# A router on raw tokens in four column tiles, and ScalarE making the rows and sums, in a two-layer attention and mixture-of-experts kernel

## The chip, the cores and the metric

The kernel runs on one core of a Trainium2 chip. The metric is the time of one execution in microseconds of device time. The core's engines are TensorE (PE; its weight loads are PEld), VectorE (DVE), ScalarE (ACT), GpSimd (POOL) and SyncE (SP, which issues most transfers); each works through its own list of instructions in order and waits on semaphores.

## The reference, cut to what matters

Two layers of cross attention and feed-forward on 2048 tokens of 256 values. The change touches the last feed-forward, a mixture of 8 experts of which each token takes 2:

```python
x = x + _L1_xattn_ref(_layernorm(x), ctx_1024, ctx_1024, mask, ...)
x = x + _L1_ffn_ref(_layernorm(x), norm_scale, w_router, w_up, w_down)

def _L1_ffn_ref(x, norm_scale, w_router, w_up, w_down):
    skip = x
    xn = rms_norm(x, norm_scale)
    scores = xn @ w_router.T
    scores_topk, idx = jax.lax.top_k(scores, 2)
    weights = softmax(scores_topk)
    u, gate = split(xn @ w_up[expert].T)
    out = sum over the two experts of weights * ((u * silu(gate)) @ w_down[expert].T)
    return out + skip
```

Three things are wanted from a token x here: its layer norm (the skip, added to the residual x), the layer norm after the RMS norm (the row that the experts read), and the eight scores.

## The kernel before, in words

There is no scheduler: each engine's list is written out by hand, and the order in the code is the order of work on that engine. The 2048 tokens lie in `x_res` as 16 tiles (T = 16) of 128 tokens. Attention works over 4 blocks of 512 queries (QB = 4). TensorE makes scores (L691) and weighted values (L704), ScalarE the exponentials (L1057), VectorE normalises a group of heads (`group`, L1347 to L1361), and `out_projection` (L708) adds a token tile by way of VectorE's `add_tile` (L1339: the add L1341, then the statistics of the tile, L1343). The last four tiles' projections come behind the last group, at the end of `fast_attention`.

Then `moe`. VectorE makes mean and variance of each token (`moments`, L1293), ScalarE a square root, VectorE the layer norm of all 16 tiles into `xr` (L1447), statistics of `xr` for the RMS norm (L1291), a second square root, and stages each tile; TensorE turns the staged tiles in eight pairs (`turn_tokens`, L646), ScalarE copies each pair to `xnT`, scaled by the norm's weights (L1046, L1047). The router is 32 products, each with 128 tokens as the stationary operand and 8 columns moving (L825), into one bank that VectorE copies (L1526). Meanwhile VectorE makes the sum x + LN(x) (L1627) and the scaled rows (L1628) in two operations over all tiles.

`route` (L1517) on VectorE finds each token's two experts, ScalarE gives one exponential for the weights (L1121), TensorE counts tokens per expert (L830, L831), VectorE works out the place of each token and expert pair among 39 tiles of 128 slots (NT = 39), one expert to a tile, and TensorE multiplies one-hot tables (L835) to give for each slot its token row (`from_row`) and its output row. GpSimd then gathers each tile's rows from the stored table `x_dram` (L525). A second table product, the weights' table (`weight_table`, L854, 32 matmuls), gives each slot's weight. For each of the 39 tiles: `turn_slots` (L847), a scaled copy by ScalarE (L1127), `up_gate` (L863), SiLU, a product, `turn_h` (L872), `down` (L880), a weighted copy (L1137) and an indirect add into `out` (L531). Which expert a tile has is read by TensorE's sequencer from `expert_of` (L842).

SyncE's tail issues the experts' weights when the last tile is added (8 MB of `w_up`, 4 MB of `w_down`), then, when VectorE has made them, the sums to `out` and the rows to `x_dram`:

```python
            sp.wait_ge(sem("tile_added1"), T + 1)
            sp.dma_start(wuT, a["w_up"]).then_inc(sem("experts_loaded"), 16)
            sp.dma_start(wdT, a["w_down"]).then_inc(sem("experts_loaded"), 16)
```

## Time and profile before

| | |
|---|---|
| median of 3 runs | 1520.0 us (1519.51 to 1521.44) |
| profiled execution: own time | 1517.97 us |
| profiled execution: span | 1516.0 us |
| busy share of PE, DVE, ACT, POOL | 86%, 42%, 66%, 10% |
| mean granted TensorE clock | 0.92 |

The span runs from the first to the last instruction of the profiled execution; its own time is 1.97 us longer. Shares are averages over the whole span. Times in the rows below are microseconds from the start of the span; the granted clock is a share of 2.4 GHz.

### The profile page before, as it was taken

To read this page: it belongs to the slowest core of one execution; us is meant where nothing else is said; L and a number is where in the kernel's file an instruction comes from. 1 tells how busy PE (TensorE), PEld (TensorE's weight loads), DVE (VectorE), ACT (ScalarE), POOL (GpSimd) and SP (SyncE) were. 2 spreads that over 40 slices of the span, in tenths; PEclk is the share of its full clock that TensorE was granted. 3 is DMA by queue.
4 is the path that set the end of the run, shared out by engine and by line. 5 is a ranking of instruction groups with operands and counts; after the bars stand their busy time and mean duration, and the time that the engine had idled before them with its cause. 6 is when DMAs were issued, how large, how long until landed. Compare 5 with 4: busy or idle time off the path is not lost.

```text
span 1516.0 us, 29397 instructions
## 1 busy us (share of the span) xinstructions
PE 1299.2 (86%) x12342; PEld 586.9 (39%) x12343; DVE 633.4 (42%) x939; ACT 1006.9 (66%) x1245; POOL 155.0 (10%) x135
## 2 busy tenths in 40 slices
PE   7759999999999599624768999999999555999996
PEld 4423333333333244313632333333333143666664
DVE  4454554344443554577662231323323475222221
ACT  4549999999999133672057999999999321222221
POOL 1040000000000000110031000000000001444442
PEclk9879999999999699756988999999999757999998
DMA  7663232131211000103033010010000280222222
GB/s 272 226 239 102 76 93 75 56 110 45 67 47 32 1 1 1 45 0 129 11 133 126 2 45 2 2 45 2 2 2 2 111 338 18 42 48 42 48 42 32
DMA packets 45667, 102.71 MB, mean 68 GB/s; under 512 B 3705, under 2 KB 27897, under 8 KB 44346
## 3 DMA queue, kind: packets, MB, share of 16 engines
q1 hardware_dynamic: 37608, 89.60, 16.9%
q0 software_dynamic: 7648, 10.55, 4.2%
q8 instruction: 95, 1.56, 0.4%
q10 hardware_dynamic: 290, 0.79, 0.1%
q14 instruction: 26, 0.21, 0.0%
HBM read 66.58 MB, written 34.66 MB: 67 GB/s over the span
## 4 chain that ended last, share of the span: by engine, by line
PE 81%; DVE 8%; ACT 5%; DMA 2%; issue 2%; POOL 1%; DVEq 0%; POOLq 0%; SPq 0%; ACTq 0%
PE ps L691 26%; PE ps L704 23%; PE ps L863 9%; PE ps L799 6%; PE ps L880 4%; PE ps L817 3%; PE ps L718 2%; PE ps L577 2%; DMA arena<-stack_q 1%; PE ps L872 1%; PE ps L620 1%; DVE arena L1498 1%; PE ps L646 1%; PE ps L825 1%; DVE ln_st L1291 1%
## 5 line engine op out<-in xcount | busy, mean ns | idle before, releaser
L1057 ACT ACTIVATE streams<-ps 128x1024 f32<-128x1024 f32 x832 | 765.6, 1262 | 9.3 <-PE ps L691 8.5
L691 PE MATMUL ps<-arena 99*32 99x512 bf16 x6656 | 465.6, 383 | 14.3 <-DMA arena<-stack_q 14.1
L704 PE MATMUL ps<-streams,arena 128*32 128x512 f32 x3328 | 430.8, 593 | 1.0 <-ACT streams L1057 1.0
L691 PEld LDWEIGHTS ps<-arena 99*32 99x32 bf16 x6656 | 153.2, 96 | 420.8 <-ACT streams L1057 222.0
L863 PE MATMUL ps<-arena,streams 128*128 x312 | 140.5, 593 | 1.7 <-ACT streams L1127 1.7
L1352 DVE COPY streams<-ps 128x512 f32<-128x512 f32 x32 | 22.1, 692 | 276.5 <-PE ps L704 276.5
L704 PEld LDWEIGHTS ps<-streams,arena 128*32 128x32 f32 x3328 | 101.1, 111 | 88.1 <-ACT streams L1057 2.8
L1355 DVE RECIPROCAL streams<-streams 128x512 f32<-128x512 f32 x32 | 107.3, 3353 | 1.1
L1635 DVE TENSOR_TENSOR streams<-ps,streams 128x512 f32<-128x512 f32 x39 | 27.0, 692 | 174.5 <-ACT streams L1143 174.5
L1143 ACT ACTIVATE streams<-ps 128x512 f32<-128x512 f32 x39 | 23.3, 597 | 114.0 <-PE ps L863 114.0
L799 PE MATMUL ps<-streams 128*128 128x512 f32 x192 | 85.8, 608 | 3.0 <-ACT streams L1076 3.0
L863 PEld LDWEIGHTS ps<-arena,streams 128*128 128x128 f32 x312 | 59.1, 190 | 60.0 <-issue 58.1
L1341 DVE TENSOR_TENSOR x_res<-x_res,ps 128x256 f32<-128x256 f32 x32 | 13.4, 419 | 153.1 <-PE ps L718 153.0
L531 POOL DMA_INDIRECT out<-w_in x39 | 61.4, 1574 | 131.1 <-ACT w_in L1137 128.2
L880 PE MATMUL ps<-arena,w_in 128*128 x312 | 73.7, 380 | 0.3 <-ACT w_in L1137 0.3
L1087 ACT COPY arena<-ps 128x512 f32<-128x512 f32 x48 | 28.1, 585 | 60.4 <-PE ps L799 60.4
L508 POOL TENSOR_SCALAR streams<-streams 128x2048 f32<-128x2048 f32 x6 | 11.3, 1891 | 551.8 <-ACT streams L1107 551.8
L1334 DVE TENSOR_REDUCE mask_min<-stage 128x1 f32<-128x801 int32 (+1 forms) x32 | 31.6, 986 | 74.7 <-DMA stage<-in_mask_Bx1xSxS_if 74.3
L880 PEld LDWEIGHTS ps<-arena,w_in 128*128 128x128 f32 x312 | 56.3, 190 | 6.6 <-issue 0.5
L799 PEld LDWEIGHTS ps<-streams 128*128 128x128 f32 x192 | 37.1, 195 | 49.5 <-issue 45.4
L1137 ACT ACTIVATE w_in<-ps,w_in 128x256 f32<-128x256 f32 x39 | 18.5, 473 | 55.9 <-PE ps L880 55.9
L1473 DVE TENSOR_REDUCE amax<-arena 128x1 f32<-128x512 f32 x48 | 32.9, 686 | 51.4 <-ACT arena L1087 51.4
(238 smaller groups left out, 1148.4 us busy)
## 6 DMA issues: line engine op xcount, KB each, us to landing
arena<-stack_q SPq DMA_DIRECT2D x8, 1584.0 KB
arena<-stack_k SPq DMA_DIRECT2D x8, 1287.0 KB
stage<-in_mask_Bx1xSxS_if SPq DMA_DIRECT2D x16, 400.5 KB, 3.2
stage<-in_mask_Bx1xSxS_if SPq DMA_DIRECT2D x16, 400.0 KB, 3.1
stack_q<-w_ffn SPq DMA_DIRECT2D x8, 768.0 KB, 3.9
stack_q<-w_ffn SPq DMA_DIRECT2D x8, 512.0 KB, 4.7
arena<-in_w_down SPq DMA_DIRECT2D x1, 4096.0 KB, 32.9
stack_k<-w_ffn SPq DMA_DIRECT2D x4, 624.0 KB, 3.2
```

Source lines behind the costliest of these rows:

```text
L531: nc.gpsimd.indirect_dma_start(out[:, :], bass.IndirectOffsetOnAxis(to_row[:, j:j + 1], 0), y_nat[j % 2], None, compute_op=ALU.add).then_i ...
L577: last = mm(ps[:, b * DC + j, 0:width], weights[:, c, P * j:P * j + P], src[:, c, blk * width:blk * width + width], start=c == 0, stop=c = ...
L691: last = mm(ps[32 * c:32 * c + 32, 2 * b + i, :], k_stack[0:STACK + NPART, blk, h, at:at + 32], q_ring[0:STACK + NPART, qb % 2, h, :], sta ...
L704: last = mm(ps[32 * i:32 * i + 32, 6 + g % 2, :], v_aug[:, k, g // 2 * 4 + i, g % 2 * DK:g % 2 * DK + 32], ring[:, (2 * t + i // 2) % RING ...
L799: last = mm(ps[:, u % 4, :], w[:, c, P * r:P * r + P], xnT[:, c, tb * QW:tb * QW + QW], start=c == 0, stop=c == DC - 1)
L817: last = mm(ps[:, k % 4, 0:D], gate[:, r, at:at + P], wdownT[:, r, :], start=r == 0, stop=r == RC - 1)
L863: last = mm(ps[:, 2 * b + m, :], xsT[b][:, c, :], wuT[:, e, c, HID * m:HID * m + HID].rearrange("p a n -> p (a n)"), start=c == 0, stop=c ...
L880: last = mm(ps[:, 6 + b, 0:D], hT[b][:, r, :], wdT[:, e, r, :].rearrange("p a n -> p (a n)"), start=r == 0, stop=r == 3)
L1057: nc.scalar.activation(ring[:, n % RING, :], ps[:, 2 * (n % 3):2 * (n % 3) + 2, :].rearrange("p b n -> p (b n)"), ACT.Exp, scale=DK ** -0. ...
L1334: v.tensor_reduce(mask_min[:, ds(n, 1)], piece_i[:, 0:size], AX.X, ALU.min, apply_absolute_value=True).then_inc(sem("mask_seen"), 1)
L1355: step(v.reciprocal(heads_sum, heads_sum))
L1473: v.tensor_reduce(amax[:, m, tb * RC + r:tb * RC + r + 1], (up, gate)[m][:, r, tb * QW:tb * QW + QW], AX.X, ALU.max, apply_absolute_value= ...
```

## The change

TensorE no longer turns normalised tokens but the raw ones in `x_res`. The router is linear, so that layer norm and RMS norm can be put in behind it: score = (x W) r - mean r (sum of W), where W is the router scaled by the norm's weights and r one number per token made from the variance alone. The four blocks of 512 tokens are the moving operand and W, 32 columns wide (8 used), the stationary one, each block in its own 32 columns of the array. The logits are copied out and turned back by four transposes. These steps stand inside the attention's branch: 12 tiles are turned before the last four projections, 4 behind them. ScalarE makes the sixteen rows and the sixteen sums, one tile each, with a per-token scale and bias. The two blocks of VectorE's operations behind the one-hot tables change places. The weights' table goes from ahead of the first up products to behind them. The experts' weights are issued in three transfers: 2 MB when the third query block's scores are done, 8 MB and 2 MB when the last weighted product is done. The rows are stored ahead of the sums. The slow attention's branch gets the same steps.

```diff
+        var2 = sb("var2", [P, 2, T])
+        rstd2 = sb("rstd2", [P, 2, T])
+        shift2 = sb("shift2", [P, 2, T])
+        wr_scaled = sb("wr_scaled", [P, DC, 32])
...
-        wdT = region(E * DC * 2 * HID, E * 4 * D).rearrange("p (e r n) -> p e r n", e=E, r=4)
+        wdT = region(Q0, E * 4 * D).rearrange("p (e r n) -> p e r n", e=E, r=4)
...
+            def load_up():
+                sp.dma_start(wuT, a["w_up"]).then_inc(sem("up_loaded"), 16)
+
+            def load_down(half):
+                e = slice(E // 2 * half, E // 2 * half + E // 2)
+                sp.dma_start(wdT[:, e, :, :], a["w_down"][:, e]).then_inc(sem("down_loaded"), 16)
...
+                if l:
+                    sp.wait_ge(sem("scores_done1"), (QB - 1) * UNITS)
+                    load_down(0)
+                    sp.wait_ge(sem("heads_done1"), QB * HG * KT)
+                    load_up()
+                    load_down(1)
...
-            sp.wait_ge(sem("tile_added1"), T + 1)
-            sp.dma_start(wuT, a["w_up"]).then_inc(sem("experts_loaded"), 16)
-            sp.dma_start(wdT, a["w_down"]).then_inc(sem("experts_loaded"), 16)
...
-            sp.wait_ge(sem("rows_made"), 1)
+            sp.wait_ge(sem("rows_made"), T)
+            sp.dma_start(rows(x_dram), xr).then_inc(sem("rows_stored"), 16)
+            sp.wait_ge(sem("rows_made"), 2 * T)
             sp.dma_start(rows(out[0:S]), x_res[:, :, :]).then_inc(sem("out_stored"), 16)
             sp.dma_start(out[S:S + P], x_res[:, 0, :]).then_inc(sem("out_stored"), 16)
-            sp.wait_ge(sem("rows_made"), 2)
-            sp.dma_start(rows(x_dram), xr).then_inc(sem("rows_stored"), 16)
...
+            def turn_raw(n):
+
+                pe.wait_ge(sem("tile_added1"), 2 * n + 3)
+                if n >= 4:
+                    pe.wait_ge(sem("tokens_copied"), 3 * T // 2 + n - 1)
+                for c in range(DC):
+                    for k in range(2):
+                        last = tr(ps[:, n % 4, (2 * c + k) * P:(2 * c + k + 1) * P], x_res[:, 2 * n + k, P * c:P * c + P], ident[:, :])
+                last.then_inc(sem("tokens_turned"), 1)
+
+            def router():
+
+                for c in range(DC):
+                    last = mm(ps[:, 4, 0:E], const("ones"), wr_scaled[:, c, 0:E], start=c == 0, stop=c == DC - 1)
+                last.then_inc(sem("routed"), 1)
+                pe.wait_ge(sem("tokens_copied"), 2 * T + 2)
+                for c in range(DC):
+                    for g in range(QB):
+                        last = mm(ps[32 * g:32 * g + 32, 5, :], wr_scaled[:, c, :], xnT[:, c, QW * g:QW * g + QW], start=c == 0, stop=c == DC - 1)
+                last.then_inc(sem("routed"), 1)
+                pe.wait_ge(sem("tokens_copied"), 2 * T + 3)
+                for k in range(TB):
+                    last = tr(ps[:, 0, P * k:P * k + P], logits[:, P * k:P * k + P], ident[:, :])
+                last.then_inc(sem("routed"), 1)
...
                 weighted(steps - 1)
+                if l:
+                    for n in range((T - TB) // 2):
+                        turn_raw(n)
                 for n in range(S // P - TB, S // P):
                     out_projection(n)
+                if l:
+                    for n in range((T - TB) // 2, T // 2):
+                        turn_raw(n)
+                    router()
...
-                turn_tokens("f1")
-                pe.wait_ge(sem("tokens_copied"), 4 * T // 2 + 2)
-                for t in range(T):
-                    for c in range(DC):
-                        last = mm(ps[:, 5, E * t:E * t + E], xnT[:, c, P * t:P * t + P], wrT[:, c, :], start=c == 0, stop=c == DC - 1)
-                last.then_inc(sem("routed"), 1)
...
-                pe.wait_ge(sem("experts_loaded"), 32)
-                pe.wait_ge(sem("placed"), 1)
+                pe.wait_ge(sem("up_loaded"), 16)
                 pe.wait_ge(sem("slots_known"), 1)
...
+                    if isinstance(j, int) and j == 0:
+                        weight_table()
+                        pe.wait_ge(sem("down_loaded"), 32)
...
                 turn_slots(0, 1)
-                weight_table()
+                pe.wait_ge(sem("placed"), 1)
...
+                for n in range(T // 2):
+                    act.wait_ge(sem("tokens_turned"), 3 * T // 2 + n + 3)
+                    nc.scalar.copy(xnT[:, :, 2 * P * n:2 * P * n + 2 * P], ps[:, n % 4, :].rearrange("p (c n) -> p c n", c=DC)).then_inc(sem("tokens_copied"), 1)
+                    if n == 5:
+                        nc.scalar.activation(ln_std[:, 0:1], const("ones")[:, 0:1], ACT.Sqrt).then_inc(sem("squared"), 1)
+                act.wait_ge(sem("var_done"), NORM["f1"] + 1)
+                nc.scalar.activation(var2[:, :, :], var2[:, :, :], ACT.Sqrt).then_inc(sem("std_done"), 1)
+
+                act.wait_ge(sem("routed"), 2)
+                nc.scalar.copy(logits, ps[:, 5, :]).then_inc(sem("tokens_copied"), 1)
+                act.wait_ge(sem("var_done"), NORM["f1"] + 2)
+
+                def normal(i, to, t):
+                    nc.scalar.activation(to[:, t, :], x_res[:, t, :], ACT.Identity, scale=rstd2[:, i, t:t + 1],
+                                         bias=shift2[:, i, t:t + 1]).then_inc(sem("rows_made"), 1)
+
+                for t in range(T // 2 + 2):
+                    normal(1, xr, t)
                 act.wait_ge(sem("top2_found"), 1)
                 nc.scalar.activation(top1[:, 3, :], top1[:, 2, :], ACT.Exp).then_inc(sem("top2_exp"), 1)
+                for t in range(T // 2 + 2, T):
+                    normal(1, xr, t)
+                act.wait_ge(sem("rows_made"), T)
+                for t in range(T):
+                    normal(0, x_res, t)
...
+            v.memset(wr_scaled[:, :, :], 0.0).then_inc(sem("sums_made"), 1)
+            dve.wait_ge(sem("sums_made"), 3 + 2 * DC)
+            for c in range(DC):
+                v.tensor_scalar(wr_scaled[:, c, 0:E], wrT[:, c, :], ns_col[:, c:c + 1], None, ALU.mult).then_inc(sem("sums_made"), 1)
...
-                step(v.tensor_copy(sc, ps[:, 5, 0:T * E].rearrange("p (t e) -> p t e", t=T)))
+                step(v.tensor_tensor(eq, ps[:, 4, 0:E].unsqueeze(1).to_broadcast([P, T, E]), wide(shift2[:, 1, :]), ALU.mult))
+                dve.wait_ge(sem("routed"), 3)
+                step(v.tensor_tensor(sc.rearrange("p (g k) e -> p g k e", g=QB), ps[:, 0, :].rearrange("p (k g e) -> p g k e", k=TB, g=QB)[:, :, :, 0:E],
+                                     wide(scale).rearrange("p (g k) e -> p g k e", g=QB), ALU.mult))
+                step(v.tensor_tensor(sc, sc, eq, ALU.add))
...
-                moments(x_res, LN_EPS, "f1")
-                normalise_all("f1", xr)
-                moments(xr, RMS_EPS, "rms", raw=True)
-                stage_tokens("f1", lambda dst, i: v.tensor_scalar(dst, token(xr, i), ln_rstd[:, ds(i, 1)], None, ALU.mult))
-                dve.wait_ge(sem("staged"), 4 * T)
-                v.tensor_tensor(x_res[:, :, :], x_res[:, :, :], xr, ALU.add).then_inc(sem("rows_made"), 1)
-                v.tensor_tensor(xr, xr, ln_rstd[:, :].unsqueeze(2).to_broadcast([P, T, D]), ALU.mult).then_inc(sem("rows_made"), 1)
-                route()
+                dve.wait_ge(sem("stats_done"), (NORM["f1"] + 1) * T)
+                st = ln_st
+                step.count(v.tensor_tensor(ln_a[:, :], st[:, :, 1], st[:, :, 4], ALU.add))
+                step.count(v.tensor_tensor(ln_d[:, :], st[:, :, 1], st[:, :, 4], ALU.subtract))
+                step(v.tensor_tensor(ln_var[:, :], st[:, :, 2], st[:, :, 5], ALU.add))
+                step.count(v.tensor_scalar(ln_mean[:, :], ln_a[:, :], 0.5, None, ALU.mult))
+                step.count(v.tensor_tensor(ln_d[:, :], ln_d[:, :], ln_d[:, :], ALU.mult))
+                step(v.tensor_scalar(ln_var[:, :], ln_var[:, :], 1.0 / D, None, ALU.mult))
+                step(v.scalar_tensor_tensor(ln_var[:, :], ln_d[:, :], 0.25, ln_var[:, :], ALU.mult, ALU.add))
+                step.count(v.tensor_scalar(var2[:, 0, :], ln_var[:, :], LN_EPS, None, ALU.add))
+                step(v.tensor_scalar(var2[:, 1, :], ln_var[:, :], 1.0 + RMS_EPS, RMS_EPS * LN_EPS, ALU.mult, ALU.add))
+                dve.sem_inc(sem("var_done"), 1)
+                dve.wait_ge(sem("std_done"), NORM["f1"] + 1)
+                step(v.reciprocal(rstd2[:, :, :], var2[:, :, :]))
+                step(v.scalar_tensor_tensor(shift2[:, :, :], rstd2[:, :, :], -1.0, ln_mean[:, :].unsqueeze(1).to_broadcast([P, 2, T]), ALU.mult, ALU.mult))
+                step(v.tensor_scalar(rstd2[:, 0, :], rstd2[:, 0, :], 1.0, None, ALU.add))
+                dve.sem_inc(sem("var_done"), 1)
+                route(rstd2[:, 1, :])
```

**TensorE**, at the end of the second attention's fast branch and in `moe`. Names: `wo_pad` is the output projection's weight, `consts` holds the identity, `top` the choices, `w_ffn` the rows. Before, the projections, then (behind the slow branch's code, not shown) two loops' bodies of transposes from `stage`, the router, and the tables:

```order
L718 MATMUL ps<-wo_pad,streams 32x256 x32
...
L646 MATMUL ps<-consts,stage 128x128 x4
...
L825 MATMUL ps<-consts,streams 128x8 x32
L830 MATMUL ps<-top,w_ffn 128x128
L831 MATMUL ps<-top,w_ffn 128x128
L835 MATMUL ps<-streams 128x78 x32
L847 MATMUL ps<-consts,streams 128x128 x2
L854 MATMUL ps<-w_ffn,streams 128x117 x32
L842 TENSOR_LOAD w_in
```

Now, in the same place (`wr_scaled` is W, `stage` holds the logits):

```order
L686 MATMUL ps<-consts,x_res 128x128 x24
L764 MATMUL ps<-wo_pad,streams 32x256 x32
L686 MATMUL ps<-consts,x_res 128x128 x8
L692 MATMUL ps<-wr_scaled,consts 128x8 x2
L697 MATMUL ps<-streams,wr_scaled 32x512 x8
L701 MATMUL ps<-consts,stage 128x128 x4
...
L886 MATMUL ps<-streams 128x78 x32
L897 MATMUL ps<-consts,streams 128x128 x2
L892 TENSOR_LOAD w_in
```

Twenty-four transposes moved ahead of the projections, the router's 32 products of 8 columns became 8 of 512, and the weights' table (L904 now) no longer stands between the first turn of slots and the first expert number.

**ScalarE**, from the end of the second attention to the first slots. Names: `streams` on the left is the turned tokens, `var` the two variances, `w_ffn` the rows, `x_res` the sums.

```order
L1168 ACT_TABLE_LOAD
L1168 COPY streams<-ps 128x2x256 x6
L1170 ACT_TABLE_LOAD
L1170 ACTIVATE ln_std<-consts 128x1
L1168 COPY streams<-ps 128x2x256 x2
L1172 ACTIVATE var<-var 128x32
L1175 COPY stage<-ps 128x512
L1179 ACTIVATE w_ffn<-x_res,shift,rstd 128x256 x10
L1185 ACT_TABLE_LOAD
L1185 ACTIVATE top<-top 128x16
L1179 ACTIVATE w_ffn<-x_res,shift,rstd 128x256 x6
L1179 ACTIVATE x_res<-x_res,shift,rstd 128x256 x16
```

Before, two square roots, sixteen copies and the exponential stood here; now the exponential (`top`) stands behind ten of the sixteen rows, and all 32 rows and sums ahead of the first slots' copy.

## Rows read from the trace of the kernel before

**Rows 1.** The page: chain by engine; a costly group (busy, mean ns of one).

```profile
PE 81%; DVE 8%; ACT 5%; DMA 2%; issue 2%; POOL 1%; DVEq 0%; POOLq 0%; SPq 0%; ACTq 0%
...
L1087 ACT COPY arena<-ps 128x512 f32<-128x512 f32 x48 | 28.1, 585 | 60.4 <-PE ps L799 60.4
```

**Rows 2.** Chain in order of time, 1195 to 1282: start us, us, what.

```profile
1195.93 5.38 PE ps L718 x48
...
1202.22 0.41 DVE x_res L1341
...
1229.24 11.50 PE ps L825 x64
1240.76 0.30 DVE top L1526
...
1264.98 0.20 DVE w_in L1610
...
1269.34 0.66 PE ps L847 x2
1270.00 3.04 PE ps L854 x32
...
1277.82 3.71 PE ps L863 x8
```

**Rows 3.** Timeline: start us, us, engine, line, operation [idle before, releaser].

```profile
1180.83 1.04 PE L718 MATMUL ps<-wo_pad,streams 128*32 128x256 f32 x16
...
1182.02 0.42 DVE L1341 TENSOR_TENSOR x_res<-x_res,ps 128x256 f32<-128x256 f32 x1 [10.18 <-PE ps L718]
...
1188.39 1.07 PE L704 MATMUL ps<-streams,arena 128*32 128x512 f32 x8 [0.48 <-ACT streams L1057]
...
1224.98 0.67 PE L646 MATMUL ps<-consts,stage 128*128 128x128 f32 x4 [0.17 <-ACT streams L1047]
```

**Rows 4.** Windows: length, busy of PE, PEld, DVE, ACT, POOL, PEclk, DMA share.

```profile
1191.00:1192.00 1.00, 0.00 (x0) 0.00 (x0) 0.99 (x1) 0.00 (x0) 0.00 (x0) 0.50 0.00 0
...
1201.00:1202.00 1.00, 1.00 (x20) 0.39 (x12) 0.63 (x2) 0.00 (x0) 0.00 (x0) 0.95 0.06 16
...
1225.00:1226.00 1.00, 0.80 (x5) 0.56 (x6) 0.78 (x3) 1.00 (x3) 0.00 (x0) 1.00 0.76 328
...
1272.00:1273.00 1.00, 1.00 (x13) 1.00 (x12) 0.00 (x0) 0.00 (x0) 0.61 (x1) 0.61 0.48 131
```

**Rows 5.** Timeline of the routing, VectorE and TensorE.

```profile
1244.87 0.18 DVE L1539 TENSOR_TENSOR top<-top 128x16 f32<-128x16 f32 x1
...
1245.83 0.17 DVE L1544 TENSOR_TENSOR top<-top 128x16 f32<-128x16 f32 x1
...
1246.69 0.29 DVE L1559 COPY top<-ps 128x128 f32<-128x128 f32 x1 [0.69 <-PE ps L831]
...
1261.62 0.70 PE L835 MATMUL ps<-streams 128*128 128x78 bf16 x8 [0.44 <-DVE streams L1587]
...
1263.57 0.20 DVE L1604 COPY w_in<-ps 128x39 f32<-128x39 f32 x1
```

**Rows 6.** Timeline of ScalarE, end of the tokens' copies.

```profile
1228.72 0.47 ACT L1047 ACTIVATE streams<-ps,consts 128x256 f32 x1
1229.20 1.28 ACT L1121 ACT_TABLE_LOAD   x1
```

**Rows 7.** DMA issues: KB each, us from issue to landing.

```profile
arena<-in_w_down SPq DMA_DIRECT2D x1, 4096.0 KB, 32.9
...
x_rows<-w_ffn SPq DMA_DIRECT2D x1, 2048.0 KB, 11.0
...
arena<-in_w_up SPq DMA_DIRECT2D x1, 23.1
```

**Rows 8.** Line L525, the 39 gathers, us to landing.

```profile
DMA to landing us min/median/max: 2.7/2.8/4.7
```

**Rows 9.** Timeline of the start.

```profile
8.96 5.17 PE L577 MATMUL ps<-streams,w_in 128*128 128x416 f32 x8 [8.96 <-DMA streams<-in_ctxT]
```

48 lines of the change are left out of this document (24 added, 24 removed).

## The prediction

> **What bounds the kernel now.** I read the page's chain first: TensorE carries 81% of it, VectorE 8% and ScalarE 5% [rows 1], and most of TensorE's share is attention and expert products that the change doesn't touch. So the chain in order of time comes next, between the end of the second attention and the first expert products [rows 2]. The reader is to see there a stretch of about 67 us that is one file of waits: the last token tile is added at 1202.63 (1202.22 + 0.41), the scores lie in SBUF at 1241.06 (1240.76 + 0.30), the slots are known at 1265.18 (1264.98 + 0.20), the first gathered slots are turned at 1269.34, the weights' table runs from 1270.00, and the second tile's up products start at 1277.82. From there on both kernels do the same work, so 1277.82 is where I compare. Between 1202.63 and 1241.06 lie two normalisations on VectorE, eight pairs of transposes and the router's 64 records of 11.50 us. Then the clock: the windows show TensorE's granted clock at 0.50 (1.2 GHz) in 1191 to 1192, when it has nothing to do, 0.95 in 1201 to 1202, 1.00 (2.4 GHz) in 1225 to 1226 and on its way up again only in 1272 to 1273 [rows 4], so that most of these short bursts run at 1.2 GHz: two transposes cost 0.66 us there [rows 2], four cost 0.67 us at the full clock [rows 3].
>
> **From the last tile to the scores.** The change turns raw tokens, so the twelve tiles already added (the twelfth at 1182.44 [rows 3]) are turned and copied between the last weighted product (1188.39 + 1.07 = 1189.46 [rows 3]) and the last output projections at 1195.93, while TensorE idled for VectorE's last group [rows 2]. Six copies of 0.585 us [rows 1] end near 1194, with 2 us to spare; if that cover went, each late copy would push the projections by 0.6 us. What is left after the last add: the last pair's four transposes, one copy, eight router products in four column tiles, the copy of the logits, four transposes and two VectorE operations of 0.30 us each, with 0.7 us for six handovers (one from TensorE to VectorE took 0.15: 1180.83 + 1.04 to 1182.02 [rows 3]). No row shows the router's new products; the nearest is the weighted one, eight records (four products of 512 columns, side by side) in 1.07 us at the full clock [rows 3], so two such rounds are 2.14 us at 2.4 GHz and 4.28 at 1.2.
> At 2.4 GHz: 0.67 + 0.59 + 2.14 + 0.59 + 0.67 + 0.60 + 0.70 = 6.0 us. At 1.2 GHz: 1.32 + 0.59 + 4.28 + 0.59 + 1.32 + 0.60 + 0.70 = 9.4 us.
> The last add itself depends on the clock too. A tile's projection is 1.04 us at the full clock [rows 3], against 5.38 us for three tiles here [rows 2]; then VectorE's add and statistics (0.87 us a tile) set the pace and the last add ends near 1195.93 + 1.04 + 0.15 + 3 x 0.87 + 0.42 = 1200.2. So the scores are ready between 1200.2 + 6.0 = 1206.2 and 1202.63 + 9.4 = 1212.0. I take 1207.6, nearer the fast end: transposes paced by copies had the clock at 1.00 by 1225 in this trace [rows 4], and the new ones start straight behind a stretch at full clock. **Gain 1241.06 - 1207.6 = 33.5 us (29 to 35).** VectorE's moments, the square root and three short operations (about 2.7 us behind the last add) run beside the turn and the router, 5 us and more; uncovered they would cost their excess only.
>
> **From the scores to the slots.** One operation becomes two (counted above); the picks and sums stay. The block of small operations for the expert numbers and the weights' parts moves behind the slots' numbers. VectorE started reading the slot sums at 1263.57 and can now do so when TensorE's last burst ends, 1261.62 + 0.70 and a handover of 0.1, 1262.42 [rows 5]: **gain 1.15 us**. What that block releases (the expert number, needed 4 us later) is late by 1 us and still early.
> The Exp now stands in ScalarE's line behind ten rows. A row's nearest price is 0.47 us [rows 6]; with two per-token operands instead of one I allow 0.49 start to start. From the end of the logits' copy: ten rows 4.9 and the table 1.28 [rows 6], so 6.2; the top two are found 0.7 to 1.1 for the transposes, 0.6 for the two operations and 1245.05 - 1241.06 = 4.0 [rows 5] for the picks later, 5.3 to 5.9 with the handovers. So Exp is 0.3 to 0.9 us late; before, VectorE was done with its weights at 1246.00 and waited for the counts until 1246.69 [rows 5], a slack of 0.69. **Loss 0.1 us (0 to 0.3).**
> In the trace the table's load follows the row before it at once and ends after 1.28 us: 1228.72 + 0.47, then 1229.20 [rows 6]. The Trainium skill, "ScalarE: Activation LUTs", section "What ACT_TABLE_LOAD costs", adds a drain of about 1.38 us to each switch and speaks against this place; by it the Exp would be 1.7 to 2.3 us late and the term a loss of 1.0 to 1.6, the sum about 1.3 us less. I keep the row.
>
> **Rows, stores and the gather.** The six rows behind the Exp end near 1216, so the table of rows (2 MB) is issued then. It stands in one queue behind the expert weights, now issued when the last weighted product ends, near 1189.7: before, 8 MB landed 23.1 us after issue and 12 MB 32.9 [rows 7], so 10 MB take about 28, until 1218; the first 2 MB, into the free query slot near 1094, lie under attention. The same store landed 11.0 us after its issue, with another ahead of it [rows 7], so the rows land by 1229. Slots are known at 1207.6 + (1265.18 - 1241.06) - 1.15 + 0.1 = 1230.7, so the store is hidden by about 2 us or more; beyond that it costs one for one. The weights are needed only at 1235. The output stores follow at about 1224 and may share the engines with the first gathers, which landed in 2.7 to 4.7 us [rows 8]: **loss 0.4 us (0 to 4)**; ScalarE's other sixteen rows end near 1224, eleven before it must copy slots.
>
> **First tile.** Before: turn 0.66, table 3.04, up products, a turn and a wait for its copies: 1269.34 to 1277.82, 8.5 us [rows 2]. Now the first up products start about 0.8 us behind the turn (the copies, uncovered) and the table fills the later wait. With the clock rising as far behind the first turn as before (in 1272 to 1273 [rows 4]): 0.66 + 0.8, then the up products, 3.4 us at full speed, of which the first 2.0 us pass at half, so 4.4; a turn of 0.2, and the table at 2.4 GHz, half of 3.04: 7.6. All at 2.4 GHz gives 6.5, all at 1.2 GHz 12. I take **0 (from +2 to -3.5)**, since when the clock rises is not mine to choose.
> At the start, VectorE gets three small operations near 5.5; TensorE waits for a transfer until 8.96 [rows 9], which hides them by 3 us. A later start would cost its excess.
>
> **Sum.** 33.5 + 1.15 - 0.1 - 0.4 + 0 = 34.1 us. The profiled execution took 1517.97 us with a span of 1516.0; it would take 1483.9. The runs' median is 1520.0, 2.0 above it, so I forecast 1486.0.
>
> **Rivals.**
> The stores take the chain's place: if the weights' 10 MB take a third longer beside the work of 1190 to 1218, or the rows are late, the table of rows lands near 1236 and the gather waits about 6 us: 34 - 6 = 28, 1492. For it speaks the thin margin of about 2 us, against it that 12 MB needed only 32.9 us under VectorE's normalisations [rows 7]. The Trainium skill, "DMA: Bandwidth & Descriptors", section "Issuing engines are not separate DMA queues", has all queues interleave on the same 16 engines, so the gathers get no lane of their own either; no row here shows a gather beside a store. Chance 0.15.
> The clock stays at 1.2 GHz through projections, router and first products: scores at 1212.0 (4.4 less) and 3.5 lost in the first tile: 34.1 - 7.9 = 26, 1494. For it: 0.50 at 1191, and a rise only in 1272 to 1273 [rows 4]. Chance 0.12.
> Hidden anyway: were the expert weights the bound, only their earlier start (1202.6 to 1189.7) would show, 13 us at most, or nothing. They landed at 1226 and 1236, 33 us before use. Chance 0.02, half of it with no gain.
> Slower: ScalarE's 32 rows stand ahead of its first slot copy. They start near 1206.2 (1207.6 less 0.67, 0.60 and a handover); the copy could start at 1270.00 [rows 2], so they decide from (1270 - 1206.2 - 1.5) / 32 = 1.95 us a row; at 2.1 the time would be 1525. The row's 0.47 us speaks against it. Chance 0.03.
> More than 37 us gained, at full clock throughout: 1482, chance 0.03. The forecast, with its own range 1483 to 1490, has the remaining 0.65.
>
> **What follows.** 0.2% (3 us) is about what a measurement of this kernel can tell. Faster: 0.65 + 0.15 + 0.12 + 0.03 + 0.01 = 0.96; within: 0.01; slower: 0.03. The range 1482 to 1494 takes in the first two rivals.
>
> **What would show it.** After: copies of twelve tiles in 1190 to 1195; projections nearer 3.5 than 6 us; router products of 2 to 4 us; scores in SBUF at 1206 to 1210; a first gather at 1229 to 1236 whose last releaser is VectorE; no wait of ScalarE's rows on the path; from the second up products on, the old pace. A first gather released by the rows' store, a turn of slots more than 4 us behind its gather, or scores beyond 1212 would make the number wrong.

## The result, and the profile after

The changed kernel takes 1485.22 us (median of 4 runs, 1484.61 to 1486.74) against 1519.76 us before (4 runs): a ratio of 0.9772, with a 95% interval of 0.9755 to 0.9789. The profiled execution took 1484.61 us with a span of 1482.3. The page's chain by engine answers to [rows 1]:

```profile
PE 82%; DVE 7%; ACT 4%; DMA 3%; issue 2%; POOL 1%; DVEq 0%; POOLq 0%; SPq 0%; ACTq 0%
```

The bound is the same; what shrank is the file of waits. Its chain in order of time (start us, us, what), against [rows 2]:

```profile
1194.44 6.34 PE ps L764 x64
...
1202.67 1.97 PE ps L697 x16
...
1206.39 0.30 DVE top L1598
...
1210.67 0.21 DVE top L1612
1210.89 0.87 issue
1211.76 0.76 PE ps L881 x2
...
1230.15 0.19 DVE w_in L1669
...
1231.20 2.92 DMA streams<-x_rows,w_in
...
1234.26 0.68 PE ps L897 x2
...
1235.72 6.25 PE ps L913 x8
...
1242.19 1.73 PE ps L904 x32
1243.92 3.51 PE ps L913 x8
```

L764 is the projection, L697 the router, L1598 the last operation on the scores, L1612 the mask of the chosen experts, L881 the product that counts the choices, L1669 the slots' numbers, L897 the turn of the first slots, L913 the up products, L904 the weights' table. No row of a router with 64 small products and no VectorE normalisation is left. Two rows are longer than their like before: 0.87 us of "issue" ahead of L881, where TensorE waits for nothing that the profile shows (0.14 ahead of the same product before), and up products of 6.25 us where those behind them take 3.5.

The same engines in the timeline (idle time before and its releaser in brackets), first the last weighted product (L750) and the tiles' turns (L686), then from the last add (L1414) on, at the end the second up products; it answers to [rows 3, 5, 6]:

```profile
1186.87 1.07 PE L750 MATMUL ps<-streams,arena 128*32 128x512 f32 x8 [0.48 <-ACT streams L1106]
...
1187.87 2.84 PE L686 MATMUL ps<-consts,x_res 128*128 128x128 f32 x24
...
1188.56 3.03 ACT L1168 COPY streams<-ps 128x512 f32<-128x512 f32 x6 [0.44 <-PE ps L686]
...
1200.86 0.42 DVE L1414 TENSOR_TENSOR x_res<-x_res,ps 128x256 f32<-128x256 f32 x1
...
1204.66 0.59 ACT L1175 COPY stage<-ps 128x512 f32<-128x512 f32 x1 [1.31 <-PE ps L697]
1205.14 5.02 ACT L1179 ACTIVATE w_ffn<-x_res,shift,rstd 128x256 f32<-128x256 f32 x10
...
1210.18 1.28 ACT L1185 ACT_TABLE_LOAD   x1
...
1210.59 0.29 DVE L1612 TENSOR_TENSOR top<-top 128x128 f32<-128x128 f32 x1
1211.48 0.22 ACT L1185 ACTIVATE top<-top 128x16 f32<-128x16 f32 x1
...
1211.72 0.17 DVE L1614 TENSOR_SCALAR top<-top 128x16 f32<-128x16 f32 x1 [0.85 <-ACT top L1185]
...
1211.76 0.76 PE L881 MATMUL ps<-top,w_ffn 128*128 128x128 f32 x2 [5.81 <-DVE top L1612]
...
1213.06 0.29 DVE L1631 COPY top<-ps 128x128 f32<-128x128 f32 x1 [0.67 <-PE ps L882]
...
1243.75 3.65 PE L913 MATMUL ps<-arena,streams 128*128 x8
```

Twelve tiles are turned and copied by 1191.59, while VectorE works on the last group of heads; ScalarE makes ten rows ahead of the Exp at 0.50 us each. VectorE waits 0.85 us for the Exp, and then 0.67 for the counts, so the counts come last. Windows (busy PE, PEld, DVE, ACT, POOL, then PEclk and DMA) show the clock, as [rows 4] did:

```profile
1192.00:1193.00 1.00, 0.00 (x0) 0.00 (x0) 0.96 (x2) 0.99 (x2) 0.00 (x0) 1.00 2.42 1049
1193.00:1194.00 1.00, 0.00 (x0) 0.00 (x0) 0.96 (x2) 0.11 (x1) 0.00 (x0) 0.55 0.00 0
...
1198.00:1199.00 1.00, 1.00 (x16) 0.45 (x12) 0.81 (x2) 0.00 (x0) 0.00 (x0) 0.50 0.00 0
...
1203.00:1204.00 1.00, 1.00 (x16) 0.26 (x8) 0.58 (x4) 0.23 (x1) 0.00 (x0) 1.00 0.00 0
...
1240.00:1241.00 1.00, 1.00 (x3) 0.39 (x2) 0.00 (x0) 0.00 (x0) 0.00 (x0) 0.56 0.05 16
1241.00:1242.00 1.00, 1.00 (x5) 0.47 (x4) 0.00 (x0) 0.00 (x0) 0.00 (x0) 1.00 0.00 0
```

TensorE ends its turns at 1190.71 and has nothing to do until 1194.44; the clock falls inside that gap, so the projections run at 1.2 GHz. The router runs at 2.4. The first up products find 0.50 again, until the last tenths of 1240 to 1241 (a mean of 0.56 there). The transfers (us from issue to landing), against [rows 7]:

```profile
arena<-in_w_down SPq DMA_DIRECT2D x1, 2048.0 KB, 27.6
x_rows<-w_ffn SPq DMA_DIRECT2D x1, 2048.0 KB, 7.5
...
arena<-in_w_up SPq DMA_DIRECT2D x1, 23.2
```

The rows' store, issued at 1214.67, lands at 1222.2, 8 us before the slots are known (1230.15 + 0.18 = 1230.33). The output's store, issued at 1222.67, takes 7.7 us and lands at 1230.4, 0.8 us before the first gather starts (1231.20).

**The stretch, laid side by side.** The end of the last weighted product is the natural zero: 1189.46 before [rows 3], 1187.94 after. It lay between 1187.71 and 1192.77 in the profiled executions of the changed kernel and its twelve variants, so a us or two of any difference between two spans comes from ahead of the stretch. From that zero, in us:

| | before | after | gain | forecast |
|---|---|---|---|---|
| to the scores | 51.60 | 18.74 | 32.86 | 33.5 |
| scores to slots' numbers | 24.12 | 23.65 | 0.47 | 1.05 |
| slots' numbers to first turn | 4.16 | 3.93 | 0.23 | -0.4 |
| first turn to second up products | 8.48 | 9.49 | -1.01 | 0 |
| sum | 88.36 | 55.81 | 32.55 | 34.1 |

(The second up products start at 1243.75 in the timeline, where the chain counts them from the end of the table.) The two spans differ by 33.7: 32.55 here, 1.52 ahead of the stretch, and 0.37 lost behind it.

### The profile page after: what moved, and what is told of

Read it like the earlier page. It is cut to its first block, busy times and chain, and to the rows that moved or that the text cites. A ratio compares the mean times of both kernels' runs of the same rounds, so it can differ in the third digit from the quotient of the medians.

```text
span 1482.3 us, 29204 instructions
## 1 busy us (share of the span) xinstructions
PE 1288.0 (87%) x12302; PEld 574.4 (39%) x12303; DVE 609.2 (41%) x888; ACT 1022.3 (69%) x1271; POOL 156.1 (11%) x135
## 4 chain that ended last, share of the span: by engine, by line
PE 82%; DVE 7%; ACT 4%; DMA 3%; issue 2%; POOL 1%; DVEq 0%; POOLq 0%; SPq 0%; ACTq 0%
PE ps L737 26%; PE ps L750 24%; PE ps L913 9%; PE ps L857 6%; PE ps L930 4%; PE ps L875 3%; PE ps L764 2%; PE ps L598 2%; DMA arena<-stack_q 1%; PE ps L922 1%; PE ps L641 1%; DVE arena L1566 1%; ACT streams L1153 1%; ACT streams L1156 1%; PE ps L622 1%
## 5 line engine op out<-in xcount | busy, mean ns | idle before, releaser
L750 PE MATMUL ps<-streams,arena 128*32 128x512 f32 x3328 | 430.9, 594 | 1.0 <-ACT streams L1106 1.0
L913 PE MATMUL ps<-arena,streams 128*128 x312 | 143.1, 602 | 1.4 <-ACT streams L1196 1.4
L750 PEld LDWEIGHTS ps<-streams,arena 128*32 128x32 f32 x3328 | 101.0, 111 | 88.0 <-ACT streams L1106 2.8
L913 PEld LDWEIGHTS ps<-arena,streams 128*128 128x128 f32 x312 | 60.0, 193 | 61.5 <-issue 59.6
L1414 DVE TENSOR_TENSOR x_res<-x_res,ps 128x256 f32<-128x256 f32 x32 | 13.4, 419 | 152.4 <-PE ps L764 152.1
```

Source lines behind the costliest of these rows:

```text
L750: last = mm(ps[32 * i:32 * i + 32, 6 + g % 2, :], v_aug[:, k, g // 2 * 4 + i, g % 2 * DK:g % 2 * DK + 32], ring[:, (2 * t + i // 2) % RING ...
L913: last = mm(ps[:, 2 * b + m, :], xsT[b][:, c, :], wuT[:, e, c, HID * m:HID * m + HID].rearrange("p a n -> p (a n)"), start=c == 0, stop=c ...
```

## The experiments

Every kernel is the changed one with the edit shown. "Stretch" is the time from the last weighted product's end to the second up products, 55.81 us in the changed kernel; medians are of 4 runs, or 5.

### The router in small products

```diff
-                    last = mm(ps[32 * g:32 * g + 32, 5, :], wr_scaled[:, c, :], xnT[:, c, QW * g:QW * g + QW], ...)
+                    last = mm(ps[:, 5, E * t:E * t + E], xnT[:, c, P * t:P * t + P], wr_scaled[:, c, 0:E], ...)
...
-                nc.scalar.copy(logits, ps[:, 5, :])
```

> The changed kernel with the router's products put back into 64 of 8 columns each (16 token tiles by the chunks of D), now on raw tokens, and no logits copy and no transposes of the logits behind them. In the changed kernel's trace the router took 1.92 us, the copy of the logits 0.59, the transposes 0.66, and from the last tile's add to the scores it was 5.40 us. My theory: the four column tiles are worth what the small products cost less the copy and the transposes; the router of before took 11.50 us for its products, so the scores come 11.5 - 1.9 - 0.6 - 0.7 = 7 to 8.3 us later, 1492 to 1493.5 us. Rival: most of the 11.50 us before were the wait of each tile's product on that tile's tokens, and small products that find all tokens ready take 3 to 5 us: 1485 to 1488 us.

1491.57 us; stretch 62.28. The timeline's row:

```profile
1203.42 10.08 PE L697 MATMUL ps<-wr_scaled,streams 128*128 128x8 f32 x64 [0.33 <-ACT streams L1164]
```

No product waits here, and 64 records still take 10.08 us where the column tiles take 1.92. The scores come 6.85 us later (25.59 against 18.74 from the zero). That is about 10.08 - 1.92, less the copy's 0.59 and the transposes' 0.66; I had taken the 11.50 us of [rows 2] for the products and so 1.4 too much. The rival, that waits made most of those 11.50, falls. Part of the price is the clock: TensorE is busy throughout, yet the granted clock falls from 1.00 (1205 to 1207, 20 records) to 0.50 (1209 to 1211, 11 records) while these products run. At the first rate 64 records would take some 6.4 us, an estimate, so the column tiles' gain holds a clock that stayed up as well as fewer products; no run here parts the two.

### The twelve tiles turned late

```diff
-                    for n in range((T - TB) // 2):
-                        turn_raw(n)
...
-                    for n in range((T - TB) // 2, T // 2):
+                    for n in range(T // 2):
                         turn_raw(n)
```

> The changed kernel with the turns of the twelve early token tiles put behind the output projection of the last four, where the changed kernel has them in front of it. In the changed kernel these turns take 2.84 us on TensorE and their copies 3.03 us on ScalarE, and end 3.7 us before the projections start. Theory: behind the projections they and the six copies stand between the last tile's add and the router, and what the adds of the last tiles don't cover (about 2 of 5 us) is lost; 2 to 4 us slower, 1487 to 1489 us. Rival: the projections are limited by the clock, the turns would fill the gaps between them and the adds, and TensorE would be warmer at the router: within 0.5 us, 1485.2 us.

1490.88 us, more than I expected. The timeline of ScalarE and TensorE:

```profile
1203.86 3.03 ACT L1165 COPY streams<-ps 128x512 f32<-128x512 f32 x6 [13.28 <-PE ps L686]
...
1206.91 1.28 ACT L1167 ACT_TABLE_LOAD   x1
...
1208.32 1.05 ACT L1165 COPY streams<-ps 128x512 f32<-128x512 f32 x2
...
1209.42 3.50 PE L697 MATMUL ps<-streams,wr_scaled 128*32 128x512 f32 x16 [2.19 <-ACT streams L1165]
```

The table load of the square root stood behind the six early copies; now it is on the path too, and the router, 4.3 us later, finds the clock at 0.50 and takes 3.50 us. The scores come 5.9 us later; the stretch is 60.13. The difference comes back behind them, at the counting product (0.43 us after its mask and not 1.17) and at the first up products (5.37 us and not 6.25). So the cover in front of the projections is worth 4.3 us of stretch, and my "2 of 5 us" had left out the table and the clock.

### Rows and sums by VectorE

```diff
+                for i, to in ((1, xr), (0, x_res)):
+                    for t in range(T):
+                        v.tensor_scalar(to[:, t, :], x_res[:, t, :], rstd2[:, i, t:t + 1], shift2[:, i, t:t + 1], ...)
                 route(rstd2[:, 1, :])
```

(ScalarE's 32 instructions go.)

> The changed kernel with the 16 rows and the 16 sums made by VectorE again, ahead of the routing arithmetic, and not by ScalarE beside it. In the changed kernel's trace ScalarE took 0.50 us for each of the 32. The nearest price on VectorE is 0.30 us for a row (16 of them stood ahead of the routing before, line 1526). My theory: 32 by 0.30 us = 9.6 us ahead of the first score step, of which the time until the scores arrive (about 5.4 us after the last add, less what the statistics take) hides 3 to 5 us, and the Exp loses its 0.85 us of lateness: 3.5 to 7 us slower, 1488.5 to 1492 us. Rival: the routing is not what the first tile waits for, the weights or the gather's rows are: 1485 to 1486 us.

1492.32 us; stretch 63.48, 7.7 longer.

```profile
1204.92 5.26 DVE L1700 TENSOR_SCALAR w_ffn<-x_res,rstd,shift 128x256 f32<-128x256 f32 x16
...
1210.22 5.25 DVE L1700 TENSOR_SCALAR x_res<-x_res,rstd,shift 128x256 f32<-128x256 f32 x16
```

They cost 0.33 us each, 10.6 in all (as the 16 at L1447 did before, in 5.26; the 0.30 I had taken is the price of the logits' copy at L1526), and the first can start only when the statistics are through, 1.7 us ahead of the place where VectorE turns to the logits in the changed kernel (16.4 against 18.1 us from the zero). I had let the router hide 3 to 5 us of them. The scores come 9.2 us later, of which the counting product and the first tile, both quicker here, give back 1.5.

### The weights' table in front again

```diff
+                weight_table()
                 pe.wait_ge(sem("placed"), 1)
...
-                        weight_table()
```

> The changed kernel with one part undone: the weights' table is worked out ahead of the first up products again. In the changed kernel's trace the first slots are turned at 1234.26 us, the up products start at 1235.72, and the weights that the table's last product reads are ready only at 1236.75; the table's two products took 1.73 to 1.89 us there. My theory: the table then stands on the path in front of the up products, its wait of about 1 us first, so that the up products start 1 to 3 us later and the time is 1486 to 1488 us. Rival: the up products are held by the clock's rise, not by their start (the granted clock was 0.50 until about 1241), and the table's products do the rise for them: no difference, 1485. A second rival: the table was never ahead of anything that waits, and its move is worth nothing either way; this would show as an unchanged start of the up products.

1486.27 us; stretch 57.42, 1.6 longer. Between the times alone this is not settled (ratio 0.975 to 0.9795); the timeline settles it:

```profile
1237.36 3.33 PE L904 MATMUL ps<-w_ffn,streams 128*128 128x117 bf16 x32 [1.93 <-DVE w_ffn L1686]
```

TensorE waits 1.93 us for the weights, runs the table at half the clock in 3.33, and the up products then take 4.29 and not 6.25. Both answers hold a part: the table does the clock's rise for the up products (2.0 us back), but its wait and its length cost more.

### Loads and stores: all weights late

```diff
-                    sp.wait_ge(sem("scores_done1"), (QB - 1) * UNITS)
+                    sp.wait_ge(sem("tile_added1"), T + 1)
                     load_down(0)
-                    sp.wait_ge(sem("heads_done1"), QB * HG * KT)
```

> The changed kernel with the three loads of the experts' weights all issued when the last tile has been added (about 1201 us), where the changed kernel issues the first half of w_down at 1089.7 us and the rest from 1188.4. The rows' store, issued at 1214.67 and landed at 1222.2 us, then shares the DMA queues with 12 MB of weights. The question is the margin of that store: the forecast gave it 2 us ahead of the slots' numbers, the trace of the changed kernel 8 us (slots known at 1230.33). Theory that the stores are close to the path: the store lands behind the loads, at 1237 to 1240 us, the gather waits for it, 7 to 10 us slower, 1492 to 1495 us. Rival: queues are shared so that a store of 2 MB gets its part at once and lands before 1230, and the weights of the first expert are there when its slots are: 1485 to 1486 us. In between, the up weights themselves could be what is late (23.2 us after their issue in the changed kernel), which the wait ahead of the up products would show.

1498.32 us; stretch 69.29. The chain:

```profile
1216.05 26.59 DMA x_rows<-w_ffn
...
1243.53 5.21 DMA streams<-x_rows,w_in
```

The rows' store needs 26.59 us instead of 7.5 and becomes what the gather waits for. The weights have landed by 1237.2, but the output's store, issued at 1224.05, needs 22.2 us and is still in flight, and the gather beside it takes 5.21 us instead of 2.92. From slots to first turn it is 15.90 us (3.93). So the store is hidden because the weights start at 1188. The Trainium skill, "DMA: Bandwidth & Descriptors", section "Issuing engines are not separate DMA queues", says that transfers started by different engines end on the same 16 engines and interleave; POOL's gather, slower beside SP's store, agrees.

### The Exp two rows earlier

```diff
-                for t in range(T // 2 + 2):
+                for t in range(T // 2):
                     normal(1, xr, t)
...
-                for t in range(T // 2 + 2, T):
+                for t in range(T // 2, T):
                     normal(1, xr, t)
```

> The changed kernel with the Exp of the routing behind eight rows of ScalarE and not behind ten. In the changed kernel VectorE waits 0.85 us for the Exp (line 1614, Exp's end 1211.70 us), and the product that counts the choices starts 0.87 us after the mask it reads, where this was 0.14 us before. Theory: the table load and the Exp stand behind two rows too many, and moving them 1.0 us earlier takes the wait of 0.85 us away; if the counting product's late start hangs on the Exp too, the slots are known 0.7 to 0.85 us earlier: 1484.4 us. Rival: the numbers of the slots hang on the counts alone, not on the Exp, and the late start of the counting product is TensorE's own: no difference, 1485.2 us, while the wait at the Exp goes.

1486.21 us; stretch 55.80, no change. The Exp now starts 0.03 us after its operand is ready, and VectorE's wait is gone (L1614 starts at 1210.77, as soon as the Exp has ended):

```profile
1210.52 0.22 ACT L1185 ACTIVATE top<-top 128x16 f32<-128x16 f32 x1 [0.23 <-DVE top L1611]
...
1211.42 0.77 PE L881 MATMUL ps<-top,w_ffn 128*128 128x128 f32 x2 [5.64 <-DVE top L1612]
```

L881 still starts 1.02 us after the mask's start at 1210.40 (1.17 in the changed kernel; 0.43 before, where line 830 did this work). So its lateness does not hang on the Exp.

### Work in TensorE's gaps

Three edits, each adding products whose results nobody reads:

```diff
                     for n in range((T - TB) // 2):
                         turn_raw(n)
+                    for i in range(3):
+                        mm(ps[:, 4, :], ident[:, :], consts[:, 0:512], start=True, stop=True)
```

> The changed kernel with three more products of 512 columns on TensorE, whose results nobody reads, between the twelve tiles' turns and the output projection of the last four tiles. In the changed kernel TensorE stands idle from 1190.71 to 1194.44 us, the granted clock falls to 0.50 by 1194, and the projections run at that level for 6.34 us. Theory: the idle stretch is what lets the clock fall; with work in it the projections run at 1.00 and take 3.5 to 4.0 us, so that the last tile is added 2.0 to 2.8 us earlier: 1482.6 to 1483.4 us. Rival: the clock falls all the same, the products take the place of idle time and nothing changes, 1485.2 us; or they run on past 1194.44 and put the projections off, 1486 us. Slower would also follow if the products' weights loads get in the projections' way.

1483.44 us; stretch 52.87. The timeline, and the windows from the place on where the changed kernel had 0.55 (5 to 6 us from the zero, here 1190.13):

```profile
1192.73 2.74 PE L786 MATMUL ps<-consts 128*128 128x512 f32 x6
1196.62 3.71 PE L764 MATMUL ps<-wo_pad,streams 128*32 128x256 f32 x64 [1.15 <-DVE streams L1433]
```

```profile
1195.00:1196.00 1.00, 0.47 (x2) 0.00 (x0) 0.93 (x3) 0.28 (x2) 0.00 (x0) 1.00 0.00 0
1196.00:1197.00 1.00, 0.38 (x8) 0.29 (x12) 0.56 (x1) 0.00 (x0) 0.00 (x0) 1.00 2.00 860
```

With 1.15 us of idle time before them the projections take 3.71 us, not 6.34, and the last add comes 2.66 us earlier from the zero (10.68 against 13.34).

```diff
                 last.then_inc(sem("slots_summed"), 1)
+                for i in range(3):
+                    mm(ps[:, 0, :], ident[:, :], consts[:, 0:512], start=True, stop=True)
```

> The changed kernel with three more products of 512 columns on TensorE, whose results nobody reads, behind the sums of the slots, where TensorE waits for the gathered tokens. In the changed kernel the up products of the first tile start at 1235.72 us at a granted clock of 0.50, which rises to 1.00 only at about 1241, and take 6.25 us; from the first turn to the second up products it is 9.66 us, against 8.48 in the kernel before. Theory: the idle stretch ahead of the turn is what the clock falls in; with work just ahead of the turn the first up products run at 1.00: 1 to 2.8 us faster, 1482.4 to 1484.2 us. Rival: three products lie too far ahead of the turn (about 4 us, the gather's time) and the clock falls again before it: no difference, 1485.2 us.

1483.82 us; stretch 53.00. The first up products take 3.69 us:

```profile
1231.07 3.91 PE L889 MATMUL ps<-consts 128*128 128x512 f32 x6
1236.80 0.41 PE L899 MATMUL ps<-consts,streams 128*128 128x128 f32 x2 [1.82 <-DMA streams<-x_rows,w_in]
...
1238.02 3.69 PE L915 MATMUL ps<-arena,streams 128*128 x8 [0.81 <-ACT streams L1198]
```

From first turn to second up products it is 6.69 us (9.49). Both sets together:

> The changed kernel with both sets of three unread products, the one ahead of the last projections and the one behind the sums of the slots. Each alone took 2.9 and 2.8 us out of the stretch from the last weighted product to the second up products. Theory: the two stretches follow each other on one path, so they add: 5.4 to 5.8 us less than the changed kernel, 1479.4 to 1480.2 us. Rival: the chip's clock gives back elsewhere what it gets here, or the earlier first tile meets the stores or the weights: 1481.5 to 1483 us.

1480.48 us, ratio 0.9744 (0.9723 to 0.9765), stretch 50.58: 5.23 us off the changed kernel's. It is the fastest of all; its interval still overlaps the changed kernel's, so the gain is read from the stretches. The two sets alone took off 2.94 and 2.81, so they add up but for 0.5 us: the first set alone had 0.34 of its gain at the first tile, which the second set now takes, and the counting product comes 1.45 us after its mask's start (1.17).

### What holds the counting product

```diff
                     load_up()
-                    load_down(1)
...
             sp.dma_start(rows(x_dram), xr).then_inc(sem("rows_stored"), 16)
+            load_down(1)
```

> The changed kernel with the second half of w_down issued behind the rows' store (about 1215 us) and not right behind w_up (1188.4 us). The product that counts the choices started 1.17 us after the mask it reads did in the changed kernel, and 0.91 to 1.29 us in every run in which weights were still being loaded at that time; with all three loads issued at 1203 it was 2.45 us; in the kernel before and in the two runs in which the loads had landed it was 0.43 us. Theory: TensorE's own instructions for this product, which the trace shows a queue for, arrive behind the weights' packets; with w_up alone in flight, which then lands before 1208 us, the product starts 0.43 us after the mask: 0.74 us gained, of which the Exp then takes back 0.1 to 0.2, 1484.6 us. Rival: the delay has to do with the path taken by the order of ScalarE's rows beside it, and not with the loads: no difference, 1485.2 us, and the delay stays. If the second half is then late for the first down products, or the rows' store is held up by it, 1486 us or more.

1487.16 us; stretch 56.71. The theory fails: w_up alone takes 23.4 us, as long as with the rest behind it, and was still in flight: L880 (the same product) starts 1.29 us after the mask's start. The time lies where the expectation's last sentence put it, but by neither of its two ways. The second half of w_down, landed at 1229.8, puts off the output's store, which lands at 1235.0 and not 1230.4 and so meets the first gather, 4.50 us instead of 2.92:

```profile
1232.08 4.50 DMA streams<-x_rows,w_in
```

> The changed kernel with four edits together: both sets of unread products, the second half of w_down behind the rows' store, and the Exp behind eight rows and not ten. Theory: the parts add, 2.9 + 2.8 + 0.74, and the Exp's move keeps the last from being taken back by 0.1 to 0.2 us: 6.4 us, 1478.8 us (1478 to 1479.8). Rival: as soon as the counting product is on time, the route is bound by the Exp or by the store, and it is no faster than with the two sets alone: 1479.4 to 1480.2 us.

1486.27 us, stretch 53.58, 3.0 longer than with the unread products alone. The gather, again beside the output's store, leaves TensorE idle for 2.32 us (1.82 in warm_first_tile), and the up products take 5.08 us (3.69):

```profile
1239.48 5.08 PE L916 MATMUL ps<-arena,streams 128*128 x8 [0.81 <-ACT streams L1199]
```

Neither theory gave that. The last run takes all weights out of the way:

```diff
-                    sp.wait_ge(sem("heads_done1"), QB * HG * KT)
-                    load_up()
-                    load_down(1)
...
             sp.dma_start(rows(x_dram), xr).then_inc(sem("rows_stored"), 16)
+            load_up()
+            load_down(1)
```

> The changed kernel with w_up and the second half of w_down both issued behind the rows' store (about 1215 us), so that no weights at all are in flight while the router and the route run. This is no faster kernel: w_up takes 23 us to land and will hold the first up products until about 1238. It is made for one stretch, from the mask of the choices to the product that counts them: 1.17 us from start to start in the changed kernel, 0.43 in the kernel before. Moving the second half of w_down alone left it at 1.29, but w_up was then still in flight (23.4 us from 1188). Theory: the delay is made by the weights in flight, ahead of TensorE's own instructions for this product; here it is 0.43 us, the slots' numbers come 0.6 to 0.74 us sooner after the scores than in the changed kernel (23.65 us there), and VectorE's wait for the Exp then shows on the path. Rival: the delay belongs to the changed program, not to the loads: it stays at 0.9 to 1.3 us and the scores to the slots take 23.65 us again. The whole: the first up products at 1238 to 1242 us and not 1235.7, 1488 to 1492 us, as the rows' store and the gather now share the queues with 6 MB.

1496.62 us, later than I gave it (w_up takes 29.7 us here, and the first five gathers a median of 13.3). The stretch it was made for:

```profile
1213.25 0.28 DVE L1609 TENSOR_TENSOR top<-top 128x128 f32<-128x128 f32 x1
...
1213.68 0.77 PE L878 MATMUL ps<-top,w_ffn 128*128 128x128 f32 x2 [5.07 <-DVE top L1609]
...
1214.39 0.17 DVE L1611 TENSOR_SCALAR top<-top 128x16 f32<-128x16 f32 x1 [0.86 <-ACT top L1182]
...
1215.10 0.29 DVE L1628 COPY top<-ps 128x128 f32<-128x128 f32 x1
```

0.43 us from mask to product, and now VectorE reads the counts with no wait behind the Exp: the Exp has become what comes last. Scores to slots: 23.02 us (23.65).

Shown, then: the product is late only where weights are in flight. In the nine profiles where they are, up to its mask, it starts 5.54 to 6.08 us after TensorE's instruction before it (7.08 with all three loads issued at 1203), whatever the mask does; in the four where they are not, it follows the mask by 0.43, three times within 5.07 us of the instruction before it. Between the two instructions TensorE leaves the attention's branch and passes over the slow branch's code, since the change put the router inside; in the kernel before, the router lay behind the branch. That the new instructions have to come over the loaded DMA engines was an inference, and the traces' packets of instructions bear it out as far as they go. In all nine late profiles a packet of 16 KB on the instruction queue q8 starts 3.0 to 4.6 us after the instruction before the product, and the product follows that packet's start by 2.50 to 2.53 us, while it follows its mask's start by anything from 0.91 to 2.45: its start goes with the packet and not with the mask. In up_behind_store, with no weights in flight, such a packet starts 0.4 us after that instruction. The trace doesn't say which engine the queue serves, nor that the branch is what calls for the packet. The Trainium skill, "Runtime: NRT & Kernel Launch", section "Instruction fetch mechanics", says that a taken branch to code outside the engine's current pages forces such a fetch; the packets agree, and no run here moved the router out of the branch alone.

## Why the prediction came out right, and where its steps missed

1486.0 was forecast, 1485.22 measured, inside the likeliest case's range. The mechanism held: the chain lost the normalisations, the pair transposes and the small products, and the rest moved forward. Not every term did.

- **To the scores, 33.5 forecast, 32.86 measured.** The projections were expected nearer 3.5 than 6 us; they ran at 1.2 GHz for 6.34, and the last add came no earlier from the zero (13.34 us; 13.17 before). The step that failed is the choice of the fast end: "the new ones start straight behind a stretch at full clock" holds for the twelve early turns, not for the projections. The turns end at 1190.71 and the clock falls in the gap behind them. With that gap filled by unread products the last add came 10.68 us from the zero, which is what the step had worked out (1200.2 - 1189.46 = 10.7). After the last add it took 5.40 us (1201.28 to 1206.68), less than the 6.0 at 2.4 GHz: the router took 1.92, not 2.14, and the handovers 0.4, not 0.7. So against the fast end, 1206.2, the last add lost 2.6 us and the way behind it gained 0.6. The value chosen, 1207.6, was close because it lay 1.4 us above that end, an allowance that no row gave: that is luck.
- **Slot sums read earlier, 1.15.** It came: VectorE reads them 0.03 us behind the last burst (1228.00 + 0.70, then 1228.73).
- **The Exp, -0.1.** Late by 0.85 us, within the 0.3 to 0.9 forecast; by itself it costs 0.1 us, as up_behind_store shows (there VectorE reads the counts at 1215.10, and could have at 1214.98: the product's end of 1214.87 and a handover of 0.11). What cost the rest is a wait that the prediction didn't have: TensorE's 0.74 us in front of the counts. The row of the table load was the right one to keep: 1210.18 + 1.28, and the Exp at 1211.48. The drain of about 1.38 us by the Trainium skill, "ScalarE: Activation LUTs", section "What ACT_TABLE_LOAD costs", isn't to be seen in this trace.
- **Rows, stores, gather, -0.4 (0 to -4).** It was +0.23: the output's store, priced as meeting the gather, had landed 0.8 us before it, and the gather took 2.92 us. Where the two met, in down_behind_store and loads_late, it took 4.50 and 5.21. The weights landed as forecast (27.6 us for about 28), but the rows' store is 8 us ahead, not 2: it landed 7.5 us after its issue at 1214.67, where the forecast counted 11.0 from the weights' landing at 1218. The rival of a late store (1492) didn't come, and loads_late shows that it is real: 12 us when all 12 MB start some 14 us after the zero.
- **First tile, 0.** Mis-sized by 1.0 us: the clock rose 6.6 us behind the first turn (near 1240.9), not 3.4 as before [rows 2, 4], so that the up products took 6.25 and not 4.4. It lies inside the range given for the term. The rival that the clock stays low throughout (4.4 us and 3.5) was half right, at the projections (2.6 us) and at the first tile (1.0), and wrong at the router.
- **The sum.** 34.1 forecast, 32.55 in the stretch. The profiled pair differs by 33.4 (1517.97 to 1484.61), with the 1.5 us ahead of the stretch in it that no term made; the medians differ by 34.5, and the interval of their ratio, 32 to 37 us, holds all three. So the nearness of 1486.0 to 1485.22 is in part luck, and the terms say more.

## What to carry to other kernels

Take the sum over the stretch that the change touches, from a point that both kernels share, and not from the span. A linear step can move in front of the normalisation that feeds it, and then runs inside work that is waiting anyway; what it leaves behind is a gap, so look at the granted clock on both sides of it, and at which transfers and which branch ends lie beside the first instruction after it. A transfer that is hidden is hidden by its start: moving one later, even the half of w_down that is needed last, by 27 us, pushed the store behind it onto the gather.

## What the runs showed of the hardware that was not expected

- TensorE's first product behind the branch came 5.5 to 6.1 us after the one before it with weights in flight, 7.1 with more of them, and within 5.1 with none; when late, it came 2.5 us after the start of a 16 KB packet on an instruction queue.
- The granted clock fell from 1.00 to 0.50 in the middle of 64 records of 8 columns each, with TensorE busy throughout: 20 of them in 2 us, then 11.
- A first gather of slots took 2.92 us with the output's 2 MB store landed, 4.50 and 5.21 beside that store; the rows' store of 2 MB took 7.5 us, or 26.6 behind 12 MB of weights issued 13 us before it.
- w_up, with nothing large in flight ahead of it, took 22.9 to 23.4 us, with 2 MB of w_down behind it or without.
- Three unread products of 512 columns (six records), 2.74 us, shortened the projections behind them by 2.63 us, and the last add came 2.66 us earlier.
